# Mixture-of-experts block on eight cores: plain fp32 down products, attention by tiles with two-head score matrices, layer norm 1 in feature-major form

## What was changed

All downs are plain fp32 on the raw weights, so that only gates and ups are split and `hhi`, `hlo` are gone; all 23 raw units stay in SBUF. Units 0 and 1 take plain fp32 gates and ups too, tile by tile. In the attention, a score matrix holds two heads, in blocks of 64 tokens, and the part above the diagonal of blocks is left out; the spread operand is the keys (`kx`) in place of the queries. Denominators come from a scan over the keys. Tile 0 goes through scores, sums, output projection and layer norm 1 ahead of tile 1. Layer norm 1 keeps features on partitions: a centring matrix is folded into the output projection, the variance is a matmul with 1/128, and its inverse root is Ln and Exp. The sigmoid becomes a tanh. The input block with the preceding tokens and the router block go through ScalarE's DMA queue.

```diff
@@ DMA queues
+            sp.dma_start(in_a[:, :], a_in).then_inc(s_in_a, 16)
+            sp.dma_start(in_const[:, :], const_in).then_inc(s_in_const, 16)
+            sp.wait_ge(s_in_b, 16)
+            for u in range(UNITS):
+                sp.dma_start(raw[:, u, :], w_units[u]).then_inc(s_raw[u], 16)
...
+            act.dma_start(in_b[:, :], b_in).then_inc(s_in_b, 16)
+            act.dma_start(in_router[:, :], router_in).then_inc(s_in_router, 16)
@@ GpSimd
+            for u in POOL_UPPER:
+                upper_weights(u)
+                lower_weights(u)
+            for u in range(POOL_UPPER[-1] + 1, UNITS):
+                lower_weights(u)
@@ ScalarE
+            def squares(t):
+                act.wait_ge(s_y, t + 1)
+                S.activation(sq[:, t, :], ycb[t], ACT.Square).then_inc(s_sq, 1)
+
+            def deviation(t):
+                act.wait_ge(s_var, t + 1)
+                S.activation(lnv[:, t, :], varb[t], ACT.Ln, bias=eps).then_inc(s_ln, 1)
+                act.wait_ge(s_ln, t + 1)
+                S.activation(rstd[:, t, :], lnv[:, t, :], ACT.Exp, scale=-0.5).then_inc(s_rstd, 1)
...
+            rectangle(0, 1)
+            rectangle(0, 0)
+            reciprocals(0)
+            squares(0)
+            rectangle(1, 1)
+            deviation(0)
+            rectangle(1, 0)
+            reciprocals(1)
+            squares(1)
+            deviation(1)
+            S.preload_act_table_set("silu_and_others")
+            tokens_upper(0)
+            tokens_upper(1)
+
+            act.wait_ge(s_lg, 1)
+            S.activation(th[:, :, :].rearrange("p t e -> p (t e)"), lgb, ACT.Tanh, scale=0.5).then_inc(s_th, 1)
...
+                S.activation(wh[:, u % W_SLOTS, :], raw[:, u, 0:GU], ACT.Copy).then_inc(s_wh, 1)
@@ VectorE
-                V.tensor_tensor(h, h, rt[:, :].unsqueeze(1).to_broadcast([P, CPU, OWN]), ALU.mult).then_inc(s_h, 1)
-
-            def lower(u):
-                dve.wait_ge(s_hhi, upper_count(u))
-                V.tensor_tensor(hlo[:, u % H_SLOTS, :], hidden(u), hhi[:, u % H_SLOTS, :].bitcast(f32),
-                                ALU.subtract).then_inc(s_hlo, 1)
+                src = (slot(u) if u < EARLY else ubank(u)).rearrange("p (c t) -> p c t", c=CPU)
+                weights = (rtb if u < EARLY else rt[:, :]).unsqueeze(1).to_broadcast([P, CPU, OWN])
+                V.tensor_tensor(slot(u).rearrange("p (c t) -> p c t", c=CPU), src, weights, ALU.mult)\
+                    .then_inc(s_h, 1)
@@ TensorE
+            def scores(t):
+
+                own = fq[:, P * t:P * t + P]
+                for r in range(PAIRS):
+                    for n in range(2):
+                        for g in range(QUADS):
+                            rows = slice(QW * g, QW * g + QW)
+                            keys = kx[rows, 2 * t + n, P * r:P * r + P]
+                            lo = 2 * P * r + P * n
+                            last = mm(bank[:, 4 + g, lo:lo + P - HALF * n], keys, own[rows, HALF * n:P], start=True,
+                                      stop=True, skip_group_check=True)
+                last.then_inc(s_score, 1)
...
+            def narrow(u, t, part):
+
+                dst = (ubank(u) if part else gbank(u))
+                for c in range(CPU):
+                    col = P * (CPU * part + c)
+                    last = mm(dst[:, OWN * c + P * t:OWN * c + P * t + P], raw[:, u, col:col + P],
+                              x1t[:, P * t:P * t + P], start=True, stop=True, skip_group_check=True)
+                return last
+
+            pe.wait_ge(s_x1, 1)
+            pe.wait_ge(s_raw[0], 16)
+            narrow(0, 0, 0)
+            output(1)
+            narrow(0, 0, 1)
+            variance(1)
+            pe.wait_ge(s_raw[1], 16)
+            narrow(1, 0, 0)
+            narrow(1, 0, 1)
+            pe.wait_ge(s_x1, 2)
...
-                for c in range(CPU):
-                    last = split_product(outb, u, P * (2 * CPU + c), hhi[:, k, OWN * c:OWN * c + OWN],
-                                         hlo[:, k, OWN * c:OWN * c + OWN], False, True)
+            def down(u, t, stop=False):
+
+                for c in range(CPU):
+                    last = mm(outb[t], slot(u)[:, OWN * c + P * t:OWN * c + P * t + P],
+                              raw[:, u, GU + P * c:GU + P * c + P], start=False, stop=stop and c == CPU - 1,
+                              skip_group_check=True)
+                return last
...
+            for u in range(2, 6):
+                gate_up(u)
...
+            downs(0)
+            gate_up(6)
             for t in range(TILES):
                 pe.wait_ge(s_rw, t + 1)
                 last = transpose(rtb[:, P * t:P * t + P], rwd[:, t].rearrange("p e r -> p (e r)"), ident)
             last.then_inc(s_rtt, 1)
+            gate_up(7)
+            gate_up(8)
+            downs(1)
+            downs(2)
+            gate_up(9)
+            downs(3)
+            downs(4)
...
+            for u in range(13, UNITS):
                 gate_up(u)
+                downs(u - 3)
+            downs(LAST - 2)
+            downs(LAST - 1)
+            for t in range(TILES):
+                pe.wait_ge(s_hlast, t + 1)
+                down(LAST, t, True).then_inc(s_out_t, 1)
```

More of the change, by code:

```diff
@@ L45 @@
 QW = HQ * HD
+HALF = P // 2
+PAIRS = HQ // 2
+BLOCKS = QUADS * PAIRS
+CHUNKS = OWN // HALF
 SW = E + HEADS
-G_BANKS, U_BANKS, SIL_SLOTS, H_SLOTS = 2, 4, 4, 4
-RAW_SLOTS, W_SLOTS = 10, 16
 NONE = -3.0e38
[L52 to L57, removed]
+NARROW = 2
+POOL_UPPER = (2, 3, 4, 5)
+EARLY = 8
+W_SLOTS, H_SLOTS, SIL_SLOTS, U_BANKS = 8, 12, 4, 3
+LAST = UNITS - 1
 A_X = 0
 A_WK = A_X + OWN
[L62 to L68, removed]
-C_CAUSAL = 0
[L71 to L76, removed]
+A_WQ = A_WK + E
+A_HMASK = A_WQ + E
+A_EPS = A_HMASK + HQ
+A_END = A_EPS + 1
+B_X = 0
+B_WV = B_X + PRE
+B_END = B_WV + E
+C_CAUSAL = 0
+C_BLK = C_CAUSAL + HALF
+C_BPRE = C_BLK + HEADS
+C_BOWN = C_BPRE + SW
+C_IDENT = C_BOWN + E
+C_CENTRE = C_IDENT + P
+C_END = C_CENTRE + P
 R_WO = 0
@@ L161, in build @@
         rt = sb("rt", [P, OWN])
[L164 to L175, removed]
@@ L187, in build @@
[L187 to L196, removed]
@@ L241, in hidden @@
[L241 to L255 removed]
+        raw = sb("raw", [P, UNITS, UW])
@@ new lines, in build @@
+        wh, wl = sb("wh", [P, W_SLOTS, GU], f32r), sb("wl", [P, W_SLOTS, GU], f32r)
+        sil = sb("sil", [P, SIL_SLOTS, HW])
+        hid = sb("hid", [P, H_SLOTS, HW])
+        bns, mv = sb("bns", [P, TILES, 6]), sb("mv", [P, TILES, 2])
+        lnf, rsf = sb("lnf", [P, TILES]), sb("rsf", [P, TILES])
+        yo = sb("yo", [P, TILES, E])
+        bank = ctx.enter_context(nc.psum_tensor("bank", [P, 8, 512], f32))
+        kqb = [bank[:, t, 0:2 * P] for t in range(TILES)]
+        prekv = bank[:, 2, :]
@@ new lines, in build @@
+        valb = bank[:, 3, :]
+        vkwb = bank[:, 0, 0:3 * P]
+        st0, st1 = bank[:, 2, 0:SW], bank[:, 2, 288:288 + E]
+        den = [bank[:, 2, 256 + HEADS * t:256 + HEADS * t + HEADS] for t in range(TILES)]
+        rdb = [bank[:, 1, 0:P], bank[:, 2, 0:P]]
+        numt = bank[:, 3, 0:P]
+        ycb = [bank[:, t, 0:P] for t in range(TILES)]
+        varb = [bank[:, t, P:2 * P] for t in range(TILES)]
+        lgb = bank[:, 3, 0:TILES * NE]
+        rtb = bank[:, 2, 0:OWN]
+        outb = [bank[:, 3, 0:P], bank[:, 1, 0:P]]
@@ new lines, in _ @@
+            pool.wait_ge(s_in_a, 16)
+            pool.wait_ge(s_fkq, 2)
+            for c in range(2, CHUNKS):
+                G.tensor_tensor(kx[:, c, :].rearrange("p (h k) -> p h k", h=HQ),
+                                fk[:, HALF * c:HALF * c + HALF].unsqueeze(1).to_broadcast([P, HQ, HALF]),
+                                hmask.unsqueeze(2).to_broadcast([P, HQ, HALF]), ALU.mult).then_inc(s_kxp, 1)
+            products(0)
+            products(1)
+            pool.wait_ge(s_in_router, 16)
@@ L390, in _ @@
-            split(3)
-            deviation(0, 0)
-            deviation(0, 1)
+            act.wait_ge(s_val, 1)
+            for n in range(2):
+                rows = slice(HALF * n, HALF * n + HALF)
+                for r in range(PAIRS):
+                    lo = HD * (2 * r + n)
+                    S.activation(vx[rows, :, r, lo:lo + HD],
+                                 valb[rows, :].rearrange("p (n k) -> p n k", k=QW)[:, :, lo:lo + HD], ACT.Copy)\
+                        .then_inc(s_vx, 1)
@@ L604, in after @@
                 dve.wait_ge(s_route, n)
-            V.memset(wt[:, :, NE:NE + 1], 1e-20).then_inc(s_gtake, 1)
+            dve.wait_ge(s_th, 1)
+            dve.wait_ge(s_biasp, 1)
+            V.scalar_tensor_tensor(sfc[:, :, :].rearrange("p (t g) e -> p t (g e)", t=TILES), th[:, :, :], 0.5,
+                                   biasp[:, :].unsqueeze(1).to_broadcast([P, TILES, NE]), ALU.mult, ALU.add)\
+                .then_inc(s_sfc, 1)
+            dve.wait_ge(s_sfc, 1)
+            for n in range(TILES * GROUPS):
```

(268 more changed lines are left out.)

695 lines of the change are left out of this document (274 added, 421 removed).

## The computation

```python
def _linear_attention(x, W_qkv, W_out):          # 16 heads of 8, causal
    qkv = x @ W_qkv.T
    ...
    q = (elu(q) + 1.0) * scale
    k = elu(k) + 1.0
    # per chunk, with the carried state S, Z
    attn = einsum('bhld,bhmd->bhlm', qi, ki) * causal
    num = einsum('bhlm,bhme->bhle', attn, vi) + einsum('bhld,bhde->bhle', qi, S)
    den = attn.sum(-1) + einsum('bhld,bhd->bhl', qi, Z)
    ...
    return (num / maximum(den, 1e-06)) @ W_out.T

def _route(x, gate_w, gate_bias):                # 64 experts in 8 groups
    scores = sigmoid(x @ gate_w.T)
    # 4 best groups by their two best biased scores, 8 best experts in them
    ...
    topk_w = topk_w / (sum(topk_w) + 1e-20) * 2.5

def _mlp(x, gw, uw, dw):                         # 128 -> 88 -> 128
    return silu(x @ gw.T) * (x @ uw.T) @ dw.T

x = L0_attn_x                                    # (4, 512, 128)
x = _layernorm(x + attention(x))
x = _layernorm(x + sum_e(rw[e] * _mlp_e(x)) + shared_mlp(x))
```

## The kernel as it stood

| | us |
|---|---|
| time, median of 3 runs | 97.37 (97.08 to 99.52) |
| span of the profiled execution, core 4 | 95.3 |
| PE busy | 78.4 (82%), 582 instructions |
| VectorE busy | 68.1 (71%) |
| ScalarE busy | 55.7 (58%) |
| GpSimd busy | 54.5 (57%) |
| gates and ups on TensorE, 276 matmuls | 26.9 + 26.7 + 26.7 busy |
| split downs on TensorE, 126 matmuls | 13.3 + 12.8 + 12.8 busy |
| lower halves of weights on GpSimd, 23 | 43.7 |
| HBM read | 9.91 MB |

### Profiler output for the unedited kernel

The page is one execution under the profiler, slowest core; times in us unless marked ns, Lnnn a source line. Parts: engine busy times, 40 slices in busy tenths (PEclk is TensorE's granted clock), DMA queues, the critical chain, the costliest instruction groups (busy, mean ns, idle before and its releaser), DMA issues.

```text
span 95.3 us, 1994 instructions; the slowest of 8 cores (92.9 to 95.3 us)
## 1 busy us (share of the span) xinstructions
PE 78.4 (82%) x582; PEld 70.6 (74%) x582; DVE 68.1 (71%) x144; ACT 55.7 (58%) x103; POOL 54.5 (57%) x38
## 2 busy tenths in 40 slices
PE   3898989998675699999099453899999999999930
PEld 1276657894474699999099443899999999999920
DVE  0016768715571598999999999984888888969451
ACT  0566525281799975642795245057778888459320
POOL 5000764947007999994999927045688888254100
PEclk9999999999999999999966998557999999999999
DMA  0937999899800476687001630000000000000001
GB/s 8 200 103 235 249 307 271 303 332 344 305 33 0 125 200 182 181 271 184 19 0 24 199 118 0 0 0 0 0 3 0 10 0 0 0 7 0 0 0 55
DMA packets 4330, 10.17 MB, mean 107 GB/s; under 512 B 480, under 2 KB 1120, under 8 KB 4320
## 3 DMA queue, kind: packets, MB, share of 16 engines
q1 hardware_dynamic: 4176, 9.98, 35.6%
q10 hardware_dynamic: 144, 0.07, 0.2%
HBM read 9.91 MB, written 0.13 MB: 105 GB/s over the span
## 4 chain that ended last, share of the span: by engine, by line
PE 58%; DVE 19%; issue 10%; ACT 6%; DMA 3%; DVEq 1%; ACTq 0%
PE bank L815 14%; PE bank L816 14%; PE bank L819 13%; DVE att L592 7%; PE bank L772 5%; DVE hlo L596 4%; DMA in_a<-a_in 3%; ACT wh L328 3%; PE bank L734 2%; PE bank L855 2%; PE bank L708 1%; DVE qx L536 1%; DVE bank L587 1%; DVE att L587 1%; PE bank L764 1%
## 5 line engine op out<-in xcount | busy, mean ns | idle before, releaser
L301 POOL TENSOR_TENSOR wl<-raw,wh 128x768 fp32r<-128x768 f32 x23 | 43.7, 1918 | 17.4 <-ACT wh L328 17.2
L815 PE MATMUL bank<-x1th,wh 128*128 128x256 f32 x92 | 26.9, 292 | 5.0 <-ACT qx L406 4.3
L819 PE MATMUL bank<-x1tl,wh 128*128 128x256 f32 x92 | 26.7, 291 | 0.0
L816 PE MATMUL bank<-x1th,wl 128*128 128x256 f32 x92 | 26.7, 291 | 0.0
L815 PEld LDWEIGHTS bank<-x1th,wh 128*128 128x128 f32 x92 | 18.2, 198 | 5.5 <-issue 5.5
L328 ACT ACTIVATE wh<-raw 128x768 fp32r<-128x768 f32 x22 | 18.1, 837 | 0.5 <-DMA raw<-w_units 0.5
L819 PEld LDWEIGHTS bank<-x1tl,wh 128*128 128x128 f32 x92 | 18.3, 199 | 0.0
L816 PEld LDWEIGHTS bank<-x1th,wl 128*128 128x128 f32 x92 | 18.2, 198 | 0.0
L815 PE MATMUL bank<-hhi,wh 128*128 128x256 f32 x42 | 13.3, 316 | 4.3 <-DVE hlo L596 4.3
L592 DVE TENSOR_TENSOR att<-att,rt 128x512 f32<-128x512 f32 x11 | 13.9, 1274 | 0.1
L816 PE MATMUL bank<-hhi,wl 128*128 128x256 f32 x42 | 12.8, 306 | 0.0
(11 more groups left out here) (124 smaller groups left out, 112.5 us busy)
## 6 DMA issues: line engine op xcount, KB each, us to landing
raw<-w_units SPq DMA_DIRECT2D x23, 384.0 KB, 5.3
in_pre<-pre_in SPq DMA_DIRECT2D x1, 272.0 KB, 4.6
in_a<-a_in SPq DMA_DIRECT2D x1, 256.0 KB, 3.0
in_const<-const_in SPq DMA_DIRECT2D x1, 128.0 KB, 3.8
in_router<-router_in SPq DMA_DIRECT2D x1, 128.0 KB, 5.6
in_b<-b_in SPq DMA_DIRECT2D x1, 66.5 KB, 3.0
out<-yo SPq DMA_DIRECT2D x1, 64.0 KB, 1.6
out<-yo ACTq DMA_DIRECT2D x1, 64.0 KB, 1.6
```

The costliest lines, as they stand in the source:

```text
L301: G.tensor_tensor(wl[:, u % W_SLOTS, :], raw[:, u % RAW_SLOTS, :], wh[:, u % W_SLOTS, :].bitcast(f32), ALU.subtract).then_inc(s_wl, 1)
L815: mm(dst, big, hi, start=start, stop=False, skip_group_check=True)
L816: mm(dst, small, hi, start=False, stop=False, skip_group_check=True)
L819: return mm(dst, big, lo, start=False, stop=stop, skip_group_check=True)
```

## On the chip

Run time went down by 11.8%.

| | before | after |
|---|---|---|
| time, median of 6 runs, us | 97.07 (96.36 to 99.52) | 86.28 (85.22 to 86.97) |
| ratio, with its 95% interval | | 0.8817 (0.8754 to 0.8879) |
| span of the profiled execution, slowest core | 95.3 | 85.2 |
| VectorE busy | 68.1 | 45.8 |
| ScalarE busy | 55.7 | 35.8 |

The kernel is faster by 10.8 us by the medians. The executions of a kernel fall into faster and slower ones, and a ratio compares the faster ones alone: by it, the gain is 11.5 us.

The account below looks back on a forecast made before the run. TensorE sets the time after layer norm 1: 19 us to the first expert matmul, 52.5 products, 1.5 logits, identities and transposes, 4 stalls and clock, 4 tail make 81 us of span; with 2.1 us for the timed median, 83 us, range 78 to 90.

Parts of the forecast that it names:

- the gain lies ahead of the dense products, in an earlier start: Before steady expert matmuls: the chain from last attended tile (21.1 us) to 31.9 us shortens; first expert matmul at 19 us.
- the helpers made the holes: TensorE's holes at 26 to 32 and 44 to 62 us come from ScalarE and GpSimd weight splits and from VectorE.
- TensorE would get 5.3 us more to do: Expert products: plain downs and two plain units raise TensorE's work from 47.2 to 52.5 us.
- 113 ns for a split product: Full stretch of TensorE: 53 matmuls of 256 columns take 6 us, 113 ns each.
- the other engines would seldom hold TensorE: Expert units: VectorE two passes of about 0.69 us, ScalarE and GpSimd 1.2 to 1.3 us, against 2.3 us on TensorE.
- 1.5 were set aside for logits, identities and transposes: Term of the span beside the 52.5 us of expert products: 1.5 us for these three.
- the 4 us for stalls and a lower clock: Term of the span: 4 us for stalls in the routing and a lower clock.
- The way to end slower that the forecast named: Granted clock stays at 0.70 through all 54 us of dense products: 102 us; chance of slower 0.02.
- the first expert product comes at 19 us: End of the start: smaller score work and no transposes put the first expert matmul at 19 us.
- the start of keys and queries: Beginning of the kernel: keys and queries start the same way as before the change.
- the plain units of tile 0 feed TensorE during tile 1: Start of the experts: tile 0 runs ahead alone, its plain fp32 tokens feeding the first two units with no split.
- The tail: Last term of the span: 4 us for the tail, against 4.1 us before.

## Review

### Why the prediction was right

The forecast was 83 us with a range of 78 to 90, and faster; the kernel took 86.28 us against 97.07. The main cause is that the plain downs freed VectorE, ScalarE and GpSimd of splitting hidden values, and of a third of the weight splits. That work had left TensorE idle for 6.7 us of the 18 from 44 to 62 us, all of it in waits for lower halves of hidden values (4.3 us) and for ScalarE (2.4 us), with its clock at 0.70 right after. With plain downs alone in the old kernel, attention and start untouched, the time fell from 97.56 to 90.52 us, and TensorE was full at a clock of 1.00 in that stretch, although it had 3.0 us more to do. That is 7.0 us of the 10.8 us by the medians, 6.4 of 11.5 us by the ratios. The other 4 to 5 us go with the rebuilt start, where the whole change has 48 to 54 matmul records on each core from 26 to 32 us, and the plain downs alone 30 to 34. The parts of the start were not tried one by one, but for the plain first units.

Step by step:

- That the gain lies ahead of the dense products, in an earlier start: wrong in its share. Only 4 to 5 us go with the start; 6 to 7 us came with the plain downs, which the forecast had booked above all as more work for TensorE.
- That the helpers made the holes: right. With the helpers' work put back into the new kernel and TensorE's products unchanged, the kernel took 103.05 us, and TensorE waited 7.8 us for VectorE's lower halves and 2.4 us for GpSimd's. That run overstates the cost, since all its subtractions read two SBUF tiles.
- That TensorE would get 5.3 us more to do: right in kind, a term mis-sized. The forecast took 113 ns for a split product by dividing 6 us by the 53 records of a full window. A window also counts the records that only reach into it. From start to start it is 120 ns before and after, so the 252 split products take 30.2 us and not 28.5. With 108 plain ones at 0.222 us, 24.0 us, TensorE's products take 54.2 us and not 52.5. Before they took 402 x 0.120 + 8 x 0.222 = 50.0 us, so the change adds 4.2 us.
- That the other engines would seldom hold TensorE: right, and better than allowed. On core 3 the stretch from the first expert product (22.8 us) to the last (79.2 us) is 56.4 us, of which 54.2 are products and 1.5 were set aside for logits, identities and transposes. Of the 4 us for stalls and a lower clock 0.7 us were used, and the clock was 1.00 in each of these windows. The way to end slower that the forecast named, a clock of 0.70 through all dense products, did not come.
- That the first expert product comes at 19 us: wrong. It came at 22.8 us on core 3, and at 19.5 to 23.7 us over the cores. The forecast let the start of keys and queries be as before. It was not: the first input took 3.3 to 5.2 us to land where it had taken 2.7 to 3.0, and the cores where it was late were also the slow ones (5.0 us and a span of 83.9 us on core 3, 3.3 us and 81.1 us on core 4). On core 3 TensorE also made its first products at half speed, and the delay grew from 1.7 us at the landing to 3.2 us at the scores, which start at 11.46 and 8.27 us. The chains of waits of core 3 and then of core 4 (start us, us, what; L629 is the products of the second input, L648 the scores):

```profile
1.07 4.98 DMA in_a<-a_in
...
8.24 1.67 PE bank L629 x8
...
11.46 1.05 PE bank L648 x32
```

```profile
1.06 3.32 DMA in_a<-a_in
...
5.82 0.89 PE bank L629 x8
...
8.27 1.05 PE bank L648 x32
```

That the way the inputs are issued makes the landing late is shown: with both blocks back on the first queue, and the constants behind the second input, it was 2.8 to 3.3 us on all cores. Whether the queue or the order did it is not told apart. The half speed is another matter: in that run core 3 had its first input after 2.8 us and still made the products of the second input at half speed.

```profile
6.03 1.65 PE bank L629 x8
```

That undoing it pays is not shown: the time was 85.64 us, within the noise of 86.28. The first expert product came at 19.5 to 21.4 us, still after 19 us, with a gap of 0.8 to 1.7 us ahead of it on five cores, where six had had one of 0.2 to 0.8 us. What that gap waits for is open; an instruction packet that starts 2.2 to 2.6 us before its end on each of these cores is a candidate, untested.
- That the plain units of tile 0 feed TensorE during tile 1: right, and worth more than their own time. With units 0 and 1 as split products the kernel took 92.35 us, 6.1 us more. On core 3, 2.9 us of this are the two units' own products, which no longer lie in the wait. Another part is the clock: TensorE was busy 3.3 us of 6 from 20 to 26 us, the granted clock then fell to 0.64, and products took 0.21 us in place of 0.12 for almost 6 us, about 2.6 us of loss. With matmuls that compute nothing in the waits the time came back to 90.35 us. The kernel before had seven of these ahead of its experts, which the change left out, so against a start with such matmuls in its waits the plain units are worth some 3 to 4 us (90.35 and at best 88.01 us, against 86.28 and at best 85.22 us).
- The tail: 4 us forecast, 4.7 us measured from the last product to the end of core 3's span; by the same measure it was 4.5 us before.

So on core 3, with a span of 83.9 us against the 81 us of the forecast, the start (3.8 us), the split product (1.7 us) and the tail (0.7 us) were set too low by 6.2 us, and 3.3 us of stalls did not come. The other 0.4 us of the miss of 3.3 us is that the timed median stands further above that span than was allowed. The number came as close as it did partly by luck, as these errors had opposite signs.

### What to carry to other kernels

When the engine with the most work has holes, it can pay to give it more work, if that takes work from those that make it wait: here plain downs put 3 us more on TensorE, and the kernel gained 6 to 7. Put independent work that needs no preparation (here plain products of the first tile) into the waits ahead of a dense phase; here it saved its own time and the fall of the clock behind it. When a change removes a wait, look whether something in it had kept the clock up. Price a pipelined instruction by the distance of starts in the chain, not by the records of a window.

### What the runs showed of the hardware

- After a stretch in which TensorE was busy 3.3 us of 6, its products ran at half speed, 0.21 us in place of 0.12, for almost 6 us, which is the lower of its levels of 1.2 and 2.4 GHz. The Trainium skill, page TensorE: Matmul & The Clock Gate, section "What's actually happening", says that the throttled state is the default and that activity releases it; the run with idle matmuls (a clock of 1.00 from 26 to 32 us in place of 0.64) agrees.
- Much the same share of work doesn't always cost the clock. With the helpers' work put back, TensorE worked 3.71 us of 6 from 56 to 62 us on core 3, at a clock of 1.00 there and in the next stretch. And in one execution of the kernel before, from 26 to 32 us, cores 0 and 1 both made 28 matmuls, at 1.00 and at 0.72. The three lines in this order:

```profile
56.00:62.00 6.00, 3.71 (x30) 3.37 (x29) 5.43 (x8) 1.92 (x4) 2.18 (x2) 1.00 0.01 4
...
26.00:32.00 6.00, 3.59 (x28) 3.45 (x29) 2.75 (x23) 5.97 (x13) 3.15 (x2) 1.00 0.09 20
...
26.00:32.00 6.00, 4.97 (x28) 4.83 (x29) 2.75 (x23) 5.97 (x13) 3.15 (x2) 0.72 0.16 39
```

- There is another fall of the clock, with TensorE full: in the run with idle matmuls all eight cores read 0.81 from 38 to 44 us, with 47 or 48 matmuls each, where the whole change has 54 or 55 there at 1.00.

- The granted clock of the profile reads 1.00 on core 3 from 5 to 12 us, while eight records took 1.67 us there and 0.89 us on core 4. Early in a run the durations tell more than that column.
- With two input blocks on a second queue, issued beside the first input, that input's landing was uneven over the cores: 3.3 to 5.2 us, and 3.2 to 4.9 us in the three other runs that issue them so, against 2.7 to 3.3 us in the three kernels with one queue.
